# Two gate tiles of a projection moved to the next iteration of a chunk loop

### What does this kernel compute?

```python
zxbcdt = x @ w_in.T
z, xs, Bs, Cs, dt = jnp.split(zxbcdt, [...], axis=-1)
xBC = silu(conv(concatenate([xs, Bs, Cs])) + conv_b)     # depthwise, 4 taps
...
cs = jnp.cumsum(a, axis=-1)
Ldec = jnp.where(tri, jnp.exp(cs[..., :, None] - cs[..., None, :]), 0.0)
att = jnp.einsum('bchqn,bchkn->bchqk', Cc, Bc) * Ldec
Yd = jnp.einsum('bchqk,bchkp->bchqp', att, Xdt)
...                                                      # state carried over the chunks, Yo
Y = (Yd + Yo) + D * xh
y = Y.reshape(B, L, D_INNER) * silu(z)
return y @ w_out.T
```

### What was edited?

The tiles 9 and 10 of the second half, the last two gate tiles, go from places 3 and 4 of the iteration with it = 2 (the third) to places 1 and 2 of the one with it = 3 (the fourth). The first is then behind `mix` of chunk 3, the second behind the output projection of chunk 2. The order on TensorE and on ScalarE changes together, as both read the same map; VectorE's order does not change, nor do the banks, the operands or the number of instructions that the source names. Waits that are worked out from the map follow it.

```diff
 BETWEEN = {(-1, 4): 0, (0, 0): 1, (0, 1): 2, (1, 0): 3, (1, 1): 4, (1, 2): 5,
-           (2, 0): 6, (2, 1): 7, (2, 2): 8, (2, 3): 9, (2, 4): 10}
+           (2, 0): 6, (2, 1): 7, (2, 2): 8, (3, 1): 9, (3, 2): 10}
```

### What does the profiler show before the change?

How to read it: one execution, slowest core, us unless ns; L and a number is a source line. 1 busy time by engine, 2 the same in 40 slices (tenths; PEclk the granted TensorE clock), 3 DMA queues, 4 the chain that set the end, 5 groups by cost and what they waited for, 6 DMA issues and landing times.

```text
span 536.3 us, 8791 instructions
## 1 busy us (share of the span) xinstructions
PE 520.8 (97%) x3259; PEld 457.6 (85%) x3259; DVE 445.8 (83%) x659; ACT 330.8 (62%) x516; POOL 89.3 (17%) x136
## 2 busy tenths in 40 slices
PE   7999999989999999999999999999999999999995
PEld 5886677767789999999999999999999988999983
DVE  4897798796667989879997898788978999988765
ACT  6688757853655646555667656556576665676642
POOL 5404313684300000000050000000500000140003
PEclk9999999999999999999999999999999999999998
DMA  8565532210403333222233322223333224322602
GB/s 265 172 200 167 201 106 92 53 69 22 153 1 114 123 119 119 85 102 60 110 117 119 119 93 96 76 92 119 119 117 107 78 79 152 106 71 100 216 2 78
DMA packets 15370, 58.81 MB, mean 110 GB/s; under 512 B 1984, under 2 KB 2016, under 8 KB 12256
## 3 DMA queue, kind: packets, MB, share of 16 engines
q1 hardware_dynamic: 14256, 56.40, 30.9%
q10 hardware_dynamic: 1072, 1.85, 1.3%
HBM read 53.51 MB, written 4.73 MB: 109 GB/s over the span
## 4 chain that ended last, share of the span: by engine, by line
PE 75%; DVE 12%; issue 5%; ACT 5%; DMA 1%; POOL 0%; ACTq 0%; SPq 0%; DVEq 0%; POOLq 0%
PE bank L544 25%; PE bank L545 24%; PE bank L546 24%; DVE xbc L1389 3%; DVE pair_lo L1354 1%; DMA resid<-in_x 1%; DVE att L1443 1%; PE bank L551 1%; DVE act_lo L1378 1%; DVE y L1459 1%; ACT pair_hi L913 1%; DVE normed L1494 1%; DVE state L1476 1%; ACT L1007 0%; ACT xbc L938 0%
## 5 line engine op out<-in xcount | busy, mean ns | idle before, releaser
L544 PE MATMUL bank<-t_hi,pair_hi 128*128 128x256 f32 x276 | 78.0, 283 | 1.3 <-issue 0.9
L545 PE MATMUL bank<-t_lo,pair_hi 128*128 128x256 f32 x276 | 77.3, 280 | 0.0
L546 PE MATMUL bank<-t_hi,pair_lo 128*128 128x256 f32 x276 | 77.2, 280 | 0.0
L544 PE MATMUL bank<-down_hi,g_hl 128*128 128x512 f32 x196 | 76.8, 392 | 0.1
L545 PE MATMUL bank<-down_lo,g_hl 128*128 128x512 f32 x196 | 76.4, 390 | 0.0
L546 PE MATMUL bank<-down_hi,g_hl 128*128 128x512 f32 x196 | 76.4, 390 | 0.0
L544 PE MATMUL bank<-act_hi,pair_hi 128*128 128x512 f32 (+1 forms) x204 | 72.3, 354 | 1.6 <-ACT zs L967 1.0
L546 PE MATMUL bank<-act_hi,pair_lo 128*128 128x512 f32 (+1 forms) x204 | 69.8, 342 | 0.0
L545 PE MATMUL bank<-act_lo,pair_hi 128*128 128x512 f32 (+1 forms) x204 | 69.6, 341 | 0.0
L1086 ACT ACTIVATE down_hi<-down_raw 128x1024 fp32r<-128x1024 f32 (+1 forms) x23 | 24.0, 1042 | 70.4 <-PE bank L546 70.4
L1588 DVE TENSOR_TENSOR pair_lo<-pair_raw,pair_hi 128x1024 fp32r<-128x1024 f32 x48 | 58.5, 1218 | 0.0
(11 more groups left out here) (199 smaller groups left out, 1316.7 us busy)
## 6 DMA issues: line engine op xcount, KB each, us to landing
raw<-in_units SPq DMA_DIRECT2D x24, 1024.0 KB, 4.8
down_raw<-in_downs SPq DMA_DIRECT2D x22, 512.0 KB, 3.4
pair_raw<-in_pairs SPq DMA_DIRECT2D x14, 512.0 KB, 4.6
pair_rests<-pair_lo SPq DMA_DIRECT2D x5, 512.0 KB, 5.1
pair_lo<-pair_rests SPq DMA_DIRECT2D x5, 512.0 KB, 3.5
resid<-in_x SPq DMA_DIRECT2D x8, 256.0 KB, 6.2
down_raw<-in_firsts_w SPq DMA_DIRECT2D x8, 256.0 KB, 3.5
out<-resid SPq DMA_DIRECT2D x8, 256.0 KB, 2.9
```

Of the source, the lines that this page charges most:

```text
L544: pe.matmul(dst, w_hi, m_hi, start=start, stop=False, skip_group_check=shared)
L545: pe.matmul(dst, w_hi, m_lo, start=False, stop=False, skip_group_check=shared)
L546: return pe.matmul(dst, w_lo, m_hi, start=False, stop=stop, skip_group_check=shared)
```

### What were the times without the change?

| | |
|---|---|
| time, median of 3 runs | 537.75 us (537.5 to 538.5) |
| the profiled execution's own time | 538.01 us |
| its span in the profile | 536.3 us |
| mean granted clock of TensorE | 0.996 |
| TensorE (PE) busy | 520.8 us, 97% |
| VectorE (DVE) busy | 445.8 us, 83% |
| ScalarE (ACT) busy | 330.8 us, 62% |
| GpSimd (POOL) busy | 89.3 us, 17% |

### What happened to the run time?

Change in run time: +0.44%.

The changed kernel took 540.29 us (median of 5 runs, 539.72 to 540.5) against 537.84 us before (5 runs, 537.5 to 538.5): the ratio is 1.0044, with a 95% interval of 1.0032 to 1.0055. That is 2.45 us slower. The profiled execution took 539.98 us, with a span of 538.2 us against 536.3 us: 1.9 us more.

The account below looks back on a forecast made before the run. The prediction took TensorE, busy for 97% of the span, as the bound. VectorE's late attention product adds 1.9 us, containing TensorE's 0.75 us, with TensorE's work unchanged: 539.6 us, range 537.8 to 541.2.

Parts of the forecast that it names:

- The gap of 0.96 us before the change is the fourth gate tile's wait for its bank: TensorE, where the change acts: the fourth gate tile waits until ScalarE has emptied its bank, at 89.66 us; 0.96 us idle.
- TensorE loses 0.75 us at the head of the fourth iteration, where the score product waits for the convolution's silu, on top of its old gap: Score product cannot start before about 91.1 us, where it could at 90.34: 0.75 us new idle time; the 0.96 us stays.
- Two more table loads of 1.28 us, one hidden, one in front of the exponentials of chunk 5: ScalarE has exp, silu, exp instead of silu, exp; chunk 5's exponentials start at about 106.6 instead of 103.52 us.
- A 1.2 us weight remainder on VectorE moves into the wait, so 3.1 us become 1.9: VectorE, before chunk 5's attention product: a 1.2 us remainder moves into the wait; the product starts at about 107.3, 1.9 us later.
- VectorE cannot make the delay good: From the attention product to 127.1 us VectorE was busy 21.60 of 21.7 us; TensorE waits on its normalised rows at the end.
- The way to no loss, that VectorE and GpSimd come apart and VectorE's operations get shorter: VectorE's stretch up to 127.1 us: if the shifted order parts it from GpSimd, 2 us come back, giving about 537.8 us.
- The sum, +1.9 us: Whole kernel: VectorE's 1.9 us delay, which contains TensorE's 0.75, with TensorE's work the same; 539.6 us expected.

### Why was the prediction right?

The forecast was 539.6 us, slower, with a range of 537.8 to 541.2 us. Measured were 540.29 us against 537.84 us, a ratio of 1.0044 (1.0032 to 1.0055).

The main cause: ScalarE makes the exponentials of chunk 5 about 3 us late, and VectorE, which needs them and has no idle time from there to TensorE's last wait on it, starts its attention product 1.7 to 2.0 us late and passes that on to TensorE (the larger figure counts the 0.28 us by which this execution was ahead at the first gate silus). In the changed kernel the exponentials started at 106.40 instead of 103.52 us, VectorE's attention product at 107.09 instead of 105.36 us, and 21.6 us later TensorE's last wait on VectorE ended at 128.71 instead of 127.10 us. Two runs show it. The kernel before, with nothing but one tiny silu added on ScalarE ahead of those exponentials, which brought two table loads, took 539.45 against 538.15 us (1.0025, 1.0016 to 1.0033). The changed kernel with copies for the silus of the moved tiles and with the exponentials of chunk 5 made ahead of the last tile's emptying took 537.24 against 538.15 us (0.9980, 0.9971 to 0.9989), though TensorE's order was that of the change, and its gaps at the head of the fourth iteration stood in its profiles (1.53 and 0.56 us).

Point by point:

- *The gap of 0.96 us before the change is the fourth gate tile's wait for its bank.* The tile that starts at 89.66 us is the third of the four (tile 9, the first of the two that moved), and it waits for the silu of the first (tile 7), which had the same bank. The transposes do wait for that bank too, so nothing in the sum hangs on the slip.
- *TensorE loses 0.75 us at the head of the fourth iteration, where the score product waits for the convolution's silu, on top of its old gap.* The trace has 0.55 us for that wait and 1.45 us instead of 0.96 for the other; this TensorE had come earlier. It reached the next transposes at 103.07 us, 0.77 us late after the correction for the 0.28 us by which the execution was ahead. Right, and by itself it costs little: the last run named above has the same gaps and is faster than before. It counts because ScalarE waits for the tile behind it.
- *Two more table loads of 1.28 us, one hidden, one in front of the exponentials of chunk 5.* Right: at 98.36 us, in slack, and at 105.11 us. The forecast put the exponentials at 106.6 us; they came at 106.40, or 106.68 with the 0.28 us. The Trainium skill, ScalarE: Activation LUTs, section What ACT_TABLE_LOAD costs, gives 1283 ns for the load and about 1380 ns for a drain, 2.66 us for a switch. The load agrees with 1.28 us here. The drain does not show: with the added silu the copy ahead of the load ended at 104.31 us, the load ran from 104.33 us and the exponentials began at 105.63 us. The measurement decides, so a switch costs 1.3 us in this place.
- *A 1.2 us weight remainder on VectorE moves into the wait, so 3.1 us become 1.9.* Right: it ran at 104.85 us for 1.23 us, with 2.75 us of idle time before and 1.01 us behind it.
- *VectorE cannot make the delay good.* Right: it was busy for 21.50 of 21.60 us, and the stretch lasted between 21.58 and 21.86 us in the profile of the kernel before and in four of the other six.
- *The way to no loss, that VectorE and GpSimd come apart and VectorE's operations get shorter.* It did not happen in the changed kernel (21.62 against 21.74 us). With the copies and the exponentials first the stretch did get shorter, 21.08 us, with a weight remainder in it of 1.21 us, where the kernel before has one of 2.46 us and the changed kernel one of 2.31 us. But the two engines did not come apart there: GpSimd's operation that writes r_hl started 0.03 us behind that remainder and took 2.93 us, so the two ran side by side; in the changed kernel it started 1.11 us ahead of the remainder and took 2.34 us. Together with the 0.3 us of an earlier start (an estimate from that trace) this is about the 0.9 us by which that kernel beat the one before.
- *The sum, +1.9 us.* The two profiled executions differ by 539.98 - 538.01 = 1.97 us, the medians by 2.45 us; beside other runs the changed kernel took 541.66 against 538.55 us, 3.1 us more. The part beyond 1.9 us was not in the forecast. In the first comparison it stays open: the profile shows no fall of TensorE's clock, and the five executions had a mean granted clock of 0.996 to 0.999, like the kernel before in 28 executions. In the second, the one execution with a profile (542.75 us, span 541.0 us against 538.2) has a fall of the clock behind the two gaps, which cost 1.7 us, and was 1.2 us late before it came to them. How many of the others have a fall, and whether that is all, stays open. When only ScalarE's order was put right and the silus were kept, the median was 540.8 against 538.55 us, where I had expected at most 538.9. Its profile, without a fall, has 0.8 us for the table load that stayed exposed; the two of its four executions with the lowest mean clock (0.995 and 0.994) took 541.46 and 542.4 us and the other two 539.18 and 540.15 us. That fits a fall in two of four, which no trace shows.

### What carries over to other kernels?

A tile that is moved on TensorE takes its emptying on ScalarE along, so look at what stands behind that emptying: here it was a weight rounding, a change of the function table and the exponentials that a full VectorE waited for. Find the first instruction of the engine that has no idle time up to the next common wait: the shift of that one instruction was here the shift of the span to within 0.3 us, as long as the stretch behind it kept its length. A filler that covers a latency on TensorE may also keep a fall of its clock away; the fall cost 1.7 us here, about as much as the forecast's whole sum, but no run shows that the order before is safe from it.

### What did the runs show of the hardware?

The same two gaps of TensorE are followed by a fall of the granted clock in some executions and not in others. With gaps of 1.54 and 0.55 us (TensorE busy for 1.94 us of the 4 us from 88 to 92) the changed kernel had a granted clock of 0.54 and 0.60 of full speed from 92 to 96 us in one execution, thus for most of it at 1.2 instead of 2.4 GHz, and 1.00 throughout in another, with gaps of 1.45 and 0.55 us. In the execution with the fall it was back at 1.00 from 96 us on. With copies for the silus of the moved tiles, gaps of 1.51 and 0.55 us in the profiled execution had no fall behind them either. The price of the fall was 15.39 us instead of 13.69 us from the transposes at the head of the fourth iteration to those at its end, 1.7 us, and it went straight into the time, since the exponentials of chunk 5 waited behind it: they started at 109.31 instead of 106.40 us, of which 1.2 us had been lost before the gaps. Of the eight profiles, six with the moved tiles and two with the old order, the three with a fall all had the moved tiles; the two with the old order, where the second gap is missing, had none, which is too few to say that they never do: without a profile, one execution of the kernel before took 540.83 us with a mean clock of 0.995, where its seven others beside it took 537.91 to 539.05 us with 0.996 to 0.998. The Trainium skill, TensorE: Matmul & The Clock Gate, section What's actually happening, says that the clock has two rates, set by how busy the array was recently, and that the monitor's phase is not tied to the kernel's start. The trace agrees on the two rates, and equal gaps with both outcomes fit the second.
